# Decoder layer on eight cores: Gelu's result kept in PSUM, the opening's layer norm in two pairs, two feed-forward chunks by query tile, other engine orders

### What is the reference?

```python
x = x + attn(layernorm(x), wq, bq, wk, bk, wv, bv, wo, bo)   # 512 x 512, 16 heads of 32
x = x + xattn(layernorm(x), ctx, Wq, Wkv_expand, Wout)       # causal mask, keys from ctx (latent 128)
h = gelu(layernorm(x) @ proj1.T + proj1_bias)                # hidden 2048, exact Gelu
x = x + h @ proj2.T + proj2_bias
# x: (4, 512, 512) float32; ctx: (4, 1601, 128)
```

### What does the change do?

Gelu writes its result into PSUM banks 2 and 3 instead of the SBUF tile, and the high half is made by a copy from there instead of a maximum of the tile with itself. The first two chunks' `up` are done in two parts each, one for each query tile, and `up` runs two chunks ahead of `down` instead of one. In the opening, x comes in four transfers instead of three, with the first weight load issued between the first two and the last two; statistics and normalization of the two pairs of tiles are put into the engines' lists with the rest of the work, and GpSimd waits for the opening's norm only ahead of its first low half. The weights' halves are dealt out to the engines otherwise: 9 high halves on VectorE instead of 13, 15 low halves on VectorE instead of 7. The schedule model has other costs and knows a port that VectorE and GpSimd share; PE_ORDER has another order in the attention stages.

```diff
-    ("xT", 2, 0), ("xT", 2, 1), ("warm", 31), ("warm", 24), ("warm", 33), ("up", 0)]
-for _i in range(1, CHUNKS):
-    PE_ORDER += [("up", _i), ("down", _i - 1)]
-PE_ORDER.append(("down", CHUNKS - 1))
+    ("xT", 2, 0), ("xT", 2, 1),
+    ("up", 0, 0), ("up", 1, 0), ("up", 0, 1), ("up", 1, 1)]
+for _i in range(CHUNKS):
+    PE_ORDER += [*([("up", _i + AHEAD)] if _i + AHEAD < CHUNKS else []), ("down", _i)]
...
-HIGH_ENGINE = {n: "vector" if n in (5, 6, 7, 8, 17, 19, 22, 23, 24, 25, 26, 27, 28) else "scalar" for n in range(len(LOADS))}
-LOAD_ENGINE = {n: "vector" if n in (0, 1, 2, 3, 10, 11, 21) else "gpsimd" for n in range(len(LOADS))}
+HIGH_ENGINE = {n: "vector" if n in (5, 6, 7, 8, 14, 19, 24, 26, 28) else "scalar" for n in range(len(LOADS))}
+LOAD_ENGINE = {n: "vector" if n in (0, 1, 3, 4, 8, 10, 11, 13, 18, 21, 22, 23, 24, 26, 28) else "gpsimd" for n in range(len(LOADS))}
...
+def shares_port(job, engine):
+
+    kind = job[0]
+    return engine == "gpsimd" and kind != "root" or engine == "vector" and (
+        kind in ("loadH", "loadL") or kind == "norm" and job[1] < KT or kind == "divide" and len(job) == 2)
...
+             (-0.2, ("x", 0)), (-0.1, ("x", 1)), (0.05, ("x", 2)), (0.06, ("x", 3)), (0.55, ("bias",)), (END["S", 2, 0], ("masks",))]
...
-        hid, hidH, hidL = PT[:, 0, :, :], ks[:, 0:2, 0, 0:SHARE], ks[:, 0:2, 1, 0:SHARE]
+        hid, hidH, hidL = PS[:, 2:4, 0:SHARE], ks[:, 0:2, 0, 0:SHARE], ks[:, 0:2, 1, 0:SHARE]
...
-                nc.vector.tensor_tensor(hidH[:, i % 2, :], hid[:, i % 2, :], hid[:, i % 2, :], ALU.max).then_inc(h_high, 1)
+                nc.vector.tensor_copy(hidH[:, i % 2, :], hid[:, i % 2, :]).then_inc(h_high, 1)
...
-            for tiles in ([0, 1], [2, 3]):
-                norm_stats(tiles)
-            for i in range(KT):
-                normed(i)
             for item in DVE_ORDER:
                 kind = item[0]
-                if kind == "loadL":
+                if kind == "stats":
+                    norm_stats([2 * item[1], 2 * item[1] + 1])
+                elif kind == "loadL":
```

More of the change, by code:

```diff
@@ L74, in place_of @@
     return {"QK": 0, "V": 4, "O": 6, "KV2": 8, "Q2": 0, "O2": 2}[kind] + i
+AHEAD = 2
 BURSTS = [[(0, 0), (0, 1), (0, 2)], [(0, 3), (1, 0), (1, 1)], [(1, 2), (1, 3)]]
 PE_ORDER = [
-    ("start", 4), ("xT", 0, 0), ("xT", 0, 1), ("start", 26), ("xT", 0, 2), ("start", 21), ("start", 17), ("start", 15),
-    ("start", 10), ("start", 12), ("xT", 0, 3), ("Q", 0), ("K", 0), ("Q", 1), ("start", 7), ("start", 2), ("start", 6),
-    ("start", 29), ("start", 14), ("M", 0, 0), ("start", 23), ("start", 19), ("K", 1), ("V", 0), ("start", 25),
[10 rows of a table removed]
-    ("xT", 1, 1), ("Q", 4), ("warm", 12), ("M", 4, 0), ("warm", 21), ("warm", 27), ("warm", 3), ("warm", 1),
[11 rows of a table removed]
-for _i in range(1, CHUNKS):
-    PE_ORDER += [("up", _i), ("down", _i - 1)]
-PE_ORDER.append(("down", CHUNKS - 1))
+    ("start", 46), ("xT", 0, 0), ("start", 33), ("xT", 0, 1), ("xT", 0, 2), ("xT", 0, 3), ("start", 17), ("start", 38),
+    ("K", 0), ("Q", 0), ("start", 7), ("start", 50), ("start", 44), ("M", 0, 0), ("start", 6), ("start", 42),
+    ("start", 32), ("start", 28), ("Q", 1), ("start", 47), ("K", 1), ("V", 0), ("start", 49), ("start", 36),
+    ("M", 0, 1), ("start", 41), ("start", 45), ("start", 25), ("start", 30), ("M", 0, 2), ("V", 1), ("turn", 0),
[10 rows of a table added]
+    ("warm", 27), ("warm", 1), ("M", 4, 1), ("warm", 21), ("warm", 3), ("M", 4, 2), ("Q", 7), ("turn", 4), ("K", 7),
[9 rows of a table added]
+for _i in range(CHUNKS):
+    PE_ORDER += [*([("up", _i + AHEAD)] if _i + AHEAD < CHUNKS else []), ("down", _i)]
 PE_PLACE = {item: i for i, item in enumerate(PE_ORDER)}
 assert all(PE_PLACE[kind, u] > PE_PLACE["S", u - RING, 1] for kind in "QK" for u in range(RING, UNITS))
-HIGH_ENGINE = {n: "vector" if n in (5, 6, 7, 8, 17, 19, 22, 23, 24, 25, 26, 27, 28) else "scalar" for n in range(len(LOADS))}
-LOAD_ENGINE = {n: "vector" if n in (0, 1, 2, 3, 10, 11, 21) else "gpsimd" for n in range(len(LOADS))}
+HIGH_ENGINE = {n: "vector" if n in (5, 6, 7, 8, 14, 19, 24, 26, 28) else "scalar" for n in range(len(LOADS))}
+LOAD_ENGINE = {n: "vector" if n in (0, 1, 3, 4, 8, 10, 11, 13, 18, 21, 22, 23, 24, 26, 28) else "gpsimd" for n in range(len(LOADS))}
 def last_use(name):
@@ L151, in bank_uses @@
             names = [(item[:3], item[3] == 0, item[3] == GROUPS - 1)]
+        elif kind == "up" and item[1] < len(RING_BANKS):
+            names = [(item[:2], len(item) == 2 or item[2] == 0, len(item) == 2 or item[2] == QT - 1)]
         elif kind in ("AV", "R") and len(item) == 4:
@@ L167, in bank_uses @@
                     closed[bank[name]] = 100 + i
-                full.append(name)
+                if kind != "up":
+                    full.append(name)
     return bank, earlier, {name: i for i, name in enumerate(full)}
@@ L223, in bank_free @@
         return [released(BEFORE[name])] if BEFORE[name] else []
+    for r in range(2):
+        add(("x", r), "none", (4.4, 8.7)[r])
+        add(("stats", r), "vector", 1.6, ("x", r))
+        add(("root", r), "gpsimd", 1.1, ("stats", r))
+    for t in range(KT):
+        add(("norm", t), "vector", 0.5, ("root", t // 2))
     for n, name in enumerate(LOADS):
         old = before(name)
-        add(("dma", n), "sync", 1.65, last_use(old) if old else None, ("loadH", n - LOAD_SEMS) if n >= LOAD_SEMS else None,
+        add(("dma", n), "sync", 2.9 if n == 1 else 1.4, last_use(old) if old else None, ("loadH", n - LOAD_SEMS) if n >= LOAD_SEMS else None,
             ("dma", n - 1) if n else None)
         add(("loadH", n), HIGH_ENGINE[n], 1.05 if HIGH_ENGINE[n] == "scalar" else 1.22, ("landed", n))
-        add(("landed", n), "none", 2.0, ("dma", n))
-        add(("loadL", n), LOAD_ENGINE[n], 1.23 if LOAD_ENGINE[n] == "vector" else 2.4, ("loadH", n))
+        add(("landed", n), "none", 1.2, ("dma", n))
+        add(("loadL", n), LOAD_ENGINE[n], 1.23 if LOAD_ENGINE[n] == "vector" else 2.4, ("loadH", n),
+            ("norm", KT - 1) if LOAD_ENGINE[n] == "gpsimd" else None)
     add(("ctxH",), "scalar", 0.6, ("dma", LOAD["KV2", 0]), ("V", 1))
@@ L236, in jobs @@
     for t in range(QT):
-        add(("b2", t), "gpsimd", 1.3, ("low", "xT", 2, 1), ("up", 0))
+        add(("b2", t), "gpsimd", 1.3, ("low", "xT", 2, 1))
     for item in PE_ORDER:
@@ L242, in jobs @@
             layer, t = item[1:]
-            add(item, "tensor", 0.45, *([("norm", KT + QT * (layer - 1) + t)] if layer else []), *bank_free(item))
+            add(item, "tensor", 0.45, ("norm", KT + QT * (layer - 1) + t if layer else t), *bank_free(item))
             add(("high", *item), "scalar", 0.6, item)
@@ L315, in jobs @@
         elif kind == "up":
-            i = item[1]
-            add(item, "tensor", 1.42, *halves(("F", i)), ("low", "xT", 2, 1), ("gelu", i - 3) if i >= 3 else None)
-            add(("gelu", i), "scalar", 0.45, item, ("split", i - 2) if i >= 2 else None)
+            i, whole = item[1], len(item) == 2
+            add(item, "tensor", 1.42 if whole else 0.8, *halves(("F", i)), ("low", "xT", 2, QT - 1 if whole else item[2]),
+                *([("gelu", i - 3)] if i >= 3 else bank_free(item[:2])))
+            if not whole and item[2] < QT - 1:
+                continue
+            add(("gelu", i), "scalar", 0.5, item, ("split", i - 2) if i >= 2 else None)
             add(("split", i), "vector", 0.8, ("gelu", i), ("down", i - 2) if i >= 2 else None)
@@ L327 @@
 LATER = ("loadH", "loadL", "add", "bo", "b2", "ctxH", "ctxL", "divide", "recip", "outH", "outL")
+def shares_port(job, engine):
+    kind = job[0]
+    return engine == "gpsimd" and kind != "root" or engine == "vector" and (
+        kind in ("loadH", "loadL") or kind == "norm" and job[1] < KT or kind == "divide" and len(job) == 2)
 def plan():
     work = jobs()
-    free = {"tensor": 7.5, "scalar": 5.0, "vector": 9.0, "gpsimd": 5.0, "sync": 1.0, "none": 0.0}
-    left = {engine: [job for job in work if work[job][0] == engine] for engine in free}
+    free = {"tensor": 7.5, "scalar": 5.0, "vector": 4.0, "gpsimd": 5.0, "sync": 5.0, "none": 0.0, "port": 0.0}
+    left = {engine: [job for job in work if work[job][0] == engine] for engine in free if engine != "port"}
     left["tensor"] = [job for job in left["tensor"] if job in work]
     left["tensor"].sort(key=PE_PLACE.get)
-    end, order = {}, {engine: [] for engine in free}
+    end, order = {}, {engine: [] for engine in left}
     while any(left.values()):
@@ L344, in plan @@
                     ready = max([end[need] for need in needs], default=0.0) + 0.1
-                    at = ready if engine == "none" else max(free[engine], ready)
+                    at = ready if engine == "none" else max(free[engine], ready, free["port"] if shares_port(job, engine) else 0.0)
                     hold = 0.0
@@ L356, in plan @@
             free[engine] = end[job]
+        if shares_port(job, engine):
```

(49 more changed lines are left out.)

### Where does the old version spend its time?

One profiled execution on the slowest core, in us unless ns is written; L12 is line 12 of the kernel. 1 busy time (PEld: TensorE's weight loads), 2 busy tenths in 40 slices (PEclk: granted clock), 3 DMA queues, 4 the chain that ended last, 5 costly groups with the idle time before them and its releaser, 6 DMA issues.

```text
span 233.8 us, 4783 instructions; the slowest of 8 cores (228.4 to 233.8 us)
## 1 busy us (share of the span) xinstructions
PE 194.0 (83%) x2042; PEld 146.6 (63%) x2042; DVE 155.3 (66%) x240; ACT 78.0 (33%) x123; POOL 93.6 (40%) x66
## 2 busy tenths in 40 slices
PE   1178688999999698997798699999568977778994
PEld 0167575777757445675577476777358966667992
DVE  2459998546279678357464895882856499995223
ACT  4165212043194563715115524543062110110110
POOL 3304599544059385024000795102356175744000
PEclk9999999799999799999999959999967999999998
DMA  3999511000070500010004900000150545410002
GB/s 103 308 324 334 148 25 65 0 3 0 1 270 5 157 6 0 3 26 22 0 0 153 297 4 3 7 0 3 32 150 0 172 116 163 117 62 3 0 0 90
DMA packets 5908, 18.53 MB, mean 79 GB/s; under 512 B 768, under 2 KB 896, under 8 KB 5888
## 3 DMA queue, kind: packets, MB, share of 16 engines
q1 hardware_dynamic: 5744, 18.22, 24.8%
q10 hardware_dynamic: 144, 0.01, 0.0%
HBM read 17.71 MB, written 0.52 MB: 78 GB/s over the span
## 4 chain that ended last, share of the span: by engine, by line
PE 52%; DVE 25%; DMA 10%; issue 8%; ACT 3%; SPq 1%; POOL 1%; ACTq 0%
DMA W_raw<-weights 10%; PE PS L920 9%; PE PS L780 7%; PE PS L873 6%; DVE W L1066 6%; PE PS L781 5%; PE PS L782 5%; PE PS L903 5%; DVE W L564 4%; DVE m_cols L1102 4%; PE PS L802 4%; PE PS L806 3%; PE PS L803 3%; DVE ks L1145 3%; DVE oT L1121 2%
## 5 line engine op out<-in xcount | busy, mean ns | idle before, releaser
L564 POOL TENSOR_TENSOR W<-W_raw,W 128x1024 fp32r<-128x1024 f32 x22 | 58.6, 2675 | 51.4 <-ACT W L681 31.2
L802 PE MATMUL PS<-xTH,W 128*128 128x256 f32 (+1 forms) x112 | 32.3, 314 | 5.3 <-issue 1.7
L724 ACT ACTIVATE PT<-PS 128x1024 f32<-128x1024 f32 (+3 forms) x32 | 26.1, 861 | 17.9 <-PE PS L913 17.8
L803 PE MATMUL PS<-xTH,W 128*128 128x256 f32 (+1 forms) x112 | 31.3, 305 | 0.0
L802 PEld LDWEIGHTS PS<-xTH,W 128*128 128x128 f32 x112 | 22.1, 197 | 9.8 <-issue 4.3
L873 PE MATMUL PS<-ks,qs 32*128 32x512 f32 (+1 forms) x192 | 25.5, 410 | 2.8 <-DVE ks L1086 1.2
L1102 DVE TENSOR_REDUCE m_cols<-PS 128x1 f32<-128x512 f32 x32 | 20.1, 681 | 7.6 <-PE PS L873 7.5
L1066 DVE TENSOR_TENSOR W<-W_raw 128x1024 fp32r<-128x1024 f32 x13 | 23.8, 1843 | 0.7 <-DMA W_raw<-weights 0.7
L681 ACT ACTIVATE W<-W_raw 128x1024 fp32r<-128x1024 f32 x16 | 16.8, 1059 | 18.4 <-DMA W_raw<-weights 18.2
L803 PEld LDWEIGHTS PS<-xTH,W 128*128 128x128 f32 x112 | 22.2, 198 | 1.2
L1107 DVE CUSTOM_DVE_ANT_0 PS<-PS,mask_qk 128x256 f32<-128x256 f32 (+1 forms) x32 | 17.1, 585 | 8.5 <-PE PS L873 8.5
(11 more groups left out here) (101 smaller groups left out, 343.2 us busy)
## 6 DMA issues: line engine op xcount, KB each, us to landing
W_raw<-weights SPq DMA_DIRECT2D x29, 512.0 KB, 6.0
x_in<-x SPq DMA_DIRECT2D x2, 256.0 KB, 3.1
x_in<-x SPq DMA_DIRECT2D x1, 512.0 KB, 7.1
V<-rows SPq DMA_DIRECT2D x1, 512.0 KB, 14.4
out<-x_in SPq DMA_DIRECT2D x2, 256.0 KB, 2.0
C_raw<-ctxT SPq DMA_DIRECT2D x1, 256.0 KB, 11.2
mask_qk<-masks SPq DMA_DIRECT2D x1, 256.0 KB, 4.8
V<-rows SPq DMA_DIRECT2D x1, 256.0 KB, 2.6
```

Source lines behind the costliest of these rows:

```text
L564: engine.tensor_tensor(low(name, 0, WIDE), raw(name), high(name, 0, WIDE).bitcast(F32), ALU.subtract).then_inc(wL_ready[LOAD_ENGINE[n]], 1)
L724: nc.scalar.activation(PT[:, slot(u, k), :, q0:SHARE], PS[:, 0:HPG, half + q0:half + SHARE], ACT.Exp, scale=SCALE).then_inc(s_done, 1)
L802: nc.tensor.matmul(dst, high(w, at, P), xTH[:, k, 0:n], start=k == 0, stop=False)
L803: nc.tensor.matmul(dst, low(w, at, P), xTH[:, k, 0:n], start=False, stop=False)
```

### How long did it take before?

| what | before |
| --- | --- |
| median of 3 runs | 243.25 us (235.66 to 247.04) |
| profiled execution | 235.69 us |
| its span, slowest core (4) | 233.8 us; all cores 228.4 to 233.8 us |
| TensorE busy | 194.0 us (83%), mean granted clock of core 4 0.954 |
| VectorE busy | 155.3 us (66%) |
| GpSimd busy | 93.6 us (40%) |
| ScalarE busy | 78.0 us (33%) |
| chain that ended last | PE 52%, DVE 25%, DMA 10%, issue 8% |
| hidden, low half (DVE L1145) | 16 times, mean 1329 ns, 21.3 us |
| weights, low half on GpSimd (L564) | 22 times, mean 2675 ns, 58.6 us |

### What was expected?

The prediction took VectorE to bound the middle of the feed-forward, at 4.0 us a chunk against TensorE's 2.82. It summed 235.7 - 7.5 - 1 - 1 = about 226 us, and said 227.5 us, range 221 to 237.

### Faster or slower?

The changed kernel takes 219.72 us (median of 4 runs, 219.12 to 220.45) against 240.56 us for the kernel before on the same chip (median of 4 runs, 235.66 to 247.04). The profiled execution took 219.12 us, its span is 217.2 us.

The account below looks back on a forecast made before the run.

Parts of the forecast that it names:

- self attention: Attention stages ahead of the feed-forward: their reordering was counted as nothing in the sum.
- Late chunks: Middle of the feed-forward: about seven chunks go from VectorE's 4.0 us to TensorE's 2.82 us, counted as 7.5 us won.
- Entry by query tile: Feed-forward's entry: parts by query tile let TensorE start before the second tile is split, some 1 us won.
- The dealing of the weights' halves: Feed-forward: most late low halves move to VectorE, most high halves ahead to ScalarE, so a chunk fits into 2.82 us.
- Opening: Start of the kernel: first weight ahead of half of x brings back 1 to 3 us, of which 1 us is counted.
- The way to slower: Attention stages: eight more VectorE low halves, held up by GpSimd, lose up to 14 us; about 241 us; slower chance 0.04.

### Why the prediction had the direction right and several of its parts wrong

The forecast was 227.5 us within 221 to 237. It came from the profiled execution's 235.7 us less 9.5 us (7.5 for the late chunks of the feed-forward, 1 for its entry, 1 for the opening), and was set a little higher. The kernel takes 219.72 us. It came out faster, as forecast: the ratio of 0.9281 on the 243.25 us that was the median of before at the time is 225.8 us, inside the range, though the median itself lies 1.3 us under its low end. Between the profiled executions the change is 16.6 us, where the forecast's terms add up to 9.5. That the ratio lands near the forecast is in part luck: a stage that was counted as nothing won 9.8 us, and a term that was to win 1 us lost over 4.

**The main cause of the measured outcome lies in self attention, which the forecast counted as nothing.** That is the step that failed. By the second layer norm the changed kernel is 12.1 us ahead (109.81 to 97.72 us on the profiled cores), of 16.6 us in all; 2.3 of them are the opening's. Two parts of the change bring this together: TensorE's new order, and orders of the other engines planned with the knowledge that VectorE and GpSimd share a port. With the port left out of the plan alone, the kernel took 237.6 us and reached the second norm at 108.3 to 114.1 us; with TensorE's order of before put back alone, it took 233.9 us and nothing of the win was left by the third norm. The kernel before took 238.4 us on that chip. Neither is worth its time without the other, so the time cannot be divided between them.

The mechanism is the one that the forecast named for the feed-forward, and failed to apply 150 us earlier. A VectorE operation on two SBUF operands waits while GpSimd subtracts: a weight's high half takes 1.22 us alone and 3.21 us behind a GpSimd subtraction that began just before it. Between 15 and 40 us VectorE spent 15.6 us on 8 weight halves before, 9.4 us on 7 after, and 19.0 us on 9 without the port in the plan. The projections' low halves and the maxima queue behind them in VectorE's list, and TensorE waits for these: it worked 18.7 us of the 24 from 16 to 40 us before, 23.6 after. A further part is TensorE's clock: before, the two cores that never fell to half clock on the way reached the second norm at 104.7 us, and the four that spent 6.8 to 10.2 us at a granted clock of 0.50 at 108.5 to 109.8 us; in the changed kernel no core falls there. By that comparison some 4 of the 12.1 us on the profiled core are the clock's, an estimate.

With GpSimd's early subtractions cut to fills, and no order changed, the plan without the port went from 237.6 to 229.4 us and the changed kernel stayed at 220. So about half of that loss is the stretching itself; the rest comes with the order and with the half clock in which six cores still spent 6.8 to 13.7 us, and no run here divides it further. The Trainium skill's page "SBUF — State Buffer", section "SBUF: two separate sides", says that VectorE with two SBUF inputs and a GpSimd operation that reads SBUF take the shared port pair as an exclusive lock, for the whole instruction. The trace agrees: 3.21 us against 1.22 beside a subtraction, and 1.21 us beside a fill, which reads nothing.

**Late chunks, 7.5 us.** The forecast held that Gelu in PSUM and fewer weight halves on the way turn about seven rounds of 4.0 us into 2.82. This step held: seven rounds did, and hidden's low half fell from 2.50 us to 0.42. From the fifth Gelu to the last, 9.5 us are won (39.1 to 29.6 us on the profiled cores). But from the third norm to the end only 4.0 us are (63.5 to 59.5 us), since 4.4 us are lost ahead of the fifth Gelu, and 1.0 us behind the last one, where with a lead of two chunks one `down` more is left to do.

**Entry by query tile, 1 us.** The forecast held that projections in parts by query tile let TensorE start before the second tile is split, and win some 1 us. This step failed, and the term had the wrong sign. TensorE does start earlier, 1.6 us behind the last norm instead of 4.0. But a half projection costs as much as a whole one: its 12 matmuls of 128 columns took 2.56 us, 12 matmuls of 256 columns 2.67 us at the same granted clock of 0.50, and TensorE's weight loads, as many in either, were busy all that time. At a clock of 1.00 a half took 1.34 us and a whole one 1.47. So two chunks in halves cost four projections instead of two, 5.1 us more at half clock. The first Gelu, which waits for the third half, starts 9.6 us behind the last norm (157.71 to 167.31 us) where it took 7.0 us.

The clock made this dearer. Its granted share stays at 0.50, the lower of the two levels, 1.2 GHz, for 17.1 us (13.7 to 17.1 by core), where it did so for 6.8 us before. Ahead of it TensorE waited 2.5 us for the norm, and 2.9 us before, so the wait does not explain why the stretch is longer. The change also takes out three idle matmuls between the transposes and the first projection, and on every core the clock rose only behind the last half projection. No run puts either back, so what keeps the clock down stays open. Six idle matmuls in the wait kept it at 1.00 on six cores of eight, and core 0 went from norm to last Gelu in 45.0 us instead of 52.6; on the two cores that still fell back the time stays lost, and the kernel took 217.0 us. The Trainium skill's page "TensorE: Matmul & The Clock Gate", section "What's actually happening", has the clock at 1.2 GHz after an idle time; the filled wait agrees on six cores, and cores 4 and 7, which were given the same fill and had only waits of 1.1 and 0.8 us left, fell nevertheless.

**The dealing of the weights' halves**, named as part of why a chunk fits, was not needed for it: with the old dealing put back alone the late chunks still went at 2.82 us and the kernel took 222.7 us. With Gelu's result put back into SBUF alone it took 221.3 us. Each nearly suffices for the feed-forward.

**Opening, 1 us.** It was 2.3 us on the profiled cores (first projection at 18.45 us before, 16.14 after) and 1.6 us by the medians of all cores, within the 1 to 3 us that the forecast gave before it took a part off.

**The way to slower,** eight more low halves on VectorE standing in self attention and held up to 2.5 us each, for up to 14 us, did not happen, because the new plan keeps most of them apart from GpSimd. Its size was not worked out: eight times 2.5 less 1.2 us is 10.4 us. But the danger was real: leaving the port out of the plan alone cost 18 us.

### What carries over to other kernels?

When two engines hold each other up on a shared port, look for it in every stage that uses both, not only where the chain shows it best: the same stretched instruction cost more in self attention than in the feed-forward. If engines run fixed lists made by a schedule model, the model must know such a port, and TensorE's list must be chosen together with it; ahead of the feed-forward one without the other was worth nothing here. An operand that stands between two engines can be taken out of such a conflict by putting it into PSUM, or by taking the other engine's work away from it; here each was nearly enough alone. Before splitting a matmul by columns, price its weight loads, which do not get fewer: half the columns took as long as all of them here. And check the granted clock around every wait of TensorE of some microseconds before booking a saving there.

### What was not expected of the hardware?

- TensorE stayed at a granted clock of 0.50 for 17.1 us (156.9 to 174.0 us) while it was busy for 16.5 of them.
- Twelve matmuls of 128 columns, each with its own weight load, took 2.56 us where twelve of 256 columns took 2.67 us.
- The same fill of a 2.5 us wait kept the clock at 1.00 on six cores and not on two of the same launch.
- The maximum of a tile with itself, one SBUF tile read as two operands, stretches beside GpSimd like a subtraction of two tiles (1.22 to 3.21 us, and 3.35 us for a subtraction); a subtraction with one operand in PSUM does not (425 ns beside five GpSimd subtractions in 20 us).
- A GpSimd fill of 1024 columns (0.95 us) did not stretch VectorE: a high half with 0.7 us of one beside it took 1.21 us.
